# Reordering the start and the end of an attention kernel: one-pass maxima, two query copies, and the last tile's output by quarters of heads

## The chip, the cores and the metric

The kernel runs on one core of one Trainium2 chip. Its time is device microseconds (us) of one execution. A core has five engines, each with its own instruction stream: TensorE (PE in the rows; its weight loads are PEld), VectorE (DVE), ScalarE (ACT), GpSimd (POOL) and SyncE (SP), which here only issues DMAs. They meet at semaphores.

## The reference

One attention block with 2 batches, 2048 positions, width 512 and 16 heads of 64. Keys and values are shared by all heads. Cut to what matters:

```python
xn = layernorm(x, g_in)
q = (xn @ Wq).reshape(b, n, H, DH).transpose(0, 2, 1, 3) * scale
k, v = split(xn @ Wkv)               # one key/value head for all 16 heads
k, v = concat([nk, k]), concat([nv, v])   # a null key and value ahead
sim = einsum('bhid,bjd->bhij', q, k) + concat([null_bias, attn_bias])
sim = where(causal or mask, -max, sim)
attn = softmax(sim)
out = einsum('bhij,bjd->bhid', attn, v).transpose(...).reshape(b, n, INNER)
return x + layernorm(out @ Wo, g_out)
```

## The kernel before, in words

The 2048 queries are cut into 16 tiles of 128, both batches together. A *row* is one head of one batch of one tile: 32 rows a tile, 512 in all. Tile t has (t+1)*128 keys, so rows grow from 128 to 2048 keys. For a row TensorE makes the scores (`scores`, into `sp`), VectorE adds the bias and takes a row minimum (`add_bias`, into `ps`), ScalarE takes the exponential (`exp`), TensorE transposes (`turn_p`, into `tp`), ScalarE and VectorE split the result into a high and a low f16 half (`p_high`, `p_low`), and TensorE multiplies by the values (`times_v`, into `op`). From tile 8 on, the first 512 keys of a row go another way: GpSimd splits them (`split`) and a DMA transposes them (`turn_row`). A row of tile 15 so has four steps.

All f32 products are made of three f16 matmuls (high by high, high by low, low by high). A program in Python writes the instructions of each engine in a fixed order: `steps` lists parts of rows, and `beside[step]` puts side work of the neighbouring tiles beside them. Side work comes in units: `x` (transpose of the normalised input), `q`, `k`, `v` (projections of the next tile), `att` (transpose of the attended values of the tile before) and `out` (the product with Wo). `number` gives each unit its place, `tp` its buffer. Each engine obeys its own order, and a wait at the head of an engine's order stops all that stands behind it.

**The start (the prologue).** SyncE loads x of tile 0, Wkv, four pieces of Wq, four of Wo. ScalarE's queue loads the small operands, g_out among them, and the mask. GpSimd makes the identity and fills one partition of `qb` with a constant (L476, 8192 elements of one partition). VectorE takes the moments of x (`moments_x`), waits for all five small loads and for Wkv, multiplies Wkv by g_in (L955), and takes a maximum and a minimum of each weight (L942, L943, L962, L963), each a pass of its own. GpSimd reduces them over the partitions (`over_partitions`). VectorE then normalises x, splits its transpose, takes the moments of the next x tile, which it waits for, and only then works out the scales (`scales`, L947 to L988). With them ScalarE writes the high halves of the weights and VectorE the low ones (`weights_low`, L934). GpSimd makes the four products of Wq with the null key (L589) in that time. After its low halves VectorE reduces these products (L1002), splits Wv, writes the mask row of `k2` (L1022), and takes the low halves of the queries, keys and values of tile 0. The copy of the high halves of the queries into `qb` is one DMA (L806) behind all eight `q` units. The maxima of Wo are taken beside the rows of tile 0 (`wo_maxes`), again a maximum and a minimum each.

**The end.** The last tile's `att` and `out` units (`EPILOGUE`) stand behind all rows. `att` unit i there is one half of the heads of one batch, so the first one waits for all the heads. Before it GpSimd normalises the last four heads (`denominators`, `normalise`) and then finishes the rows of tile 14 (`rows_out`). The four `att` units follow each other, then four `out` units of 24 matmuls of 256 columns; behind two of them VectorE normalises the rows of one batch (`last_rows`), and one DMA stores both.

## Time and profile before

| what | value |
|---|---|
| median of 3 runs (1967.0 to 1968.88) | 1968.76 us |
| the profiled execution's own time | 1971.22 us |
| its span, first to last instruction | 1969.5 us |
| PE busy | 1749.6 us (89%) |
| DVE busy | 1660.6 us (84%) |
| ACT busy | 1410.2 us (72%) |
| POOL busy | 894.3 us (45%) |
| mean granted TensorE clock | 0.984 |

The shares are averages over the whole span. In the page's 40 slices of 49 us the busy tenths of PE start `0789997888...` and end `...8999995`, and the granted clock starts `9889999` and ends `98`: the first slice has hardly any TensorE work and the last has half of it. The span is the time from the first to the last instruction; 1.7 us of the execution lie around it.

### The profile page before, as it was taken

What the parts mean: (1) busy time and instruction counts of PE and PEld (TensorE: products, weight loads), DVE (VectorE), ACT (ScalarE), POOL (GpSimd) and SP (SyncE); (2) the same over time, 40 slices, a digit from 0 to 9 for tenths busy, and PEclk for the clock granted to TensorE, in tenths of its full rate; (3) what the DMA queues carried; (4) which work ended last, traced back from release to release, by engine and by line L of the source; (5) the groups of instructions that cost most, each with busy time, mean ns of one, the idle gap of its engine ahead of it and who ended that gap; (6) DMA issues with size and microseconds to landing.
All of it is one profiled execution on the core that took longest, in us unless ns stands there. A gap on an engine that the chain in (4) does not pass through costs nothing.

```text
span 1969.5 us, 60418 instructions
## 1 busy us (share of the span) xinstructions
PE 1749.6 (89%) x22976; PEld 1381.5 (70%) x22976; DVE 1660.6 (84%) x4353; ACT 1410.2 (72%) x3085; POOL 894.3 (45%) x1264
## 2 busy tenths in 40 slices
PE   0789997888899898998989999998999998999995
PEld 0568886777777776776767767766766776776774
DVE  6888887788888978888888888888899888989993
ACT  1487876676777767777777777777777777778772
POOL 4054433232323117676665665554554454445443
PEclk9889999999999999999999999999999999999998
DMA  3123332222323317788767777767558565666751
GB/s 119 38 71 96 89 104 80 70 94 82 101 79 98 94 51 159 171 169 183 156 173 168 168 162 165 156 162 131 151 148 180 147 136 153 153 157 169 156 131 46
DMA packets 324736, 251.97 MB, mean 128 GB/s; under 512 B 276193, under 2 KB 282849, under 8 KB 321378
## 3 DMA queue, kind: packets, MB, share of 16 engines
q1 hardware_dynamic: 322448, 239.39, 50.0%
q10 hardware_dynamic: 2002, 8.73, 2.3%
q8 instruction: 184, 3.01, 0.6%
q14 instruction: 102, 0.84, 0.1%
HBM read 164.18 MB, written 8.39 MB: 88 GB/s over the span
## 4 chain that ended last, share of the span: by engine, by line
PE 58%; DVE 19%; issue 10%; ACT 8%; POOL 2%; DMA 2%; DVEq 0%; POOLq 0%; ACTq 0%
PE tp L639 15%; PE tp L727 13%; PE sp L715 8%; DVE ps L1147 8%; PE sp L717 8%; PE op L751 5%; PE op L755 4%; PE op L753 4%; DVE ptl L934 3%; ACT ps L843 2%; DVE qa L934 2%; DMA pt<-hl 2%; ACT pth L797 2%; ACT qa L797 1%; DVE atl L934 1%
## 5 line engine op out<-in xcount | busy, mean ns | idle before, releaser
L797 ACT ACTIVATE pth<-tp 128x512 f16<-128x512 f32 (+3 forms) x1024 | 525.1, 516 | 294.7 <-PE tp L727 286.6
L934 DVE SCALAR_TENSOR_TENSOR ptl<-tp,pth 128x512 f16<-128x512 f32 (+3 forms) x1024 | 599.1, 586 | 4.9 <-ACT pth L797 4.8
L727 PE MATMUL tp<-ident,ps 128*128 128x128 f32 x3328 | 552.3, 279 | 46.0 <-DVE ptl L934 35.5
L1147 DVE CUSTOM_DVE_ANT_0 ps<-sp,bs,rowmin 128x512 f32<-128x512 f32 (+3 forms) x768 | 496.0, 646 | 89.9 <-PE sp L717 63.2
L715 PE MATMUL sp<-k,qa 128*128 128x512 f16 (+3 forms) x1280 | 449.0, 351 | 75.4 <-DVE rowmin L1147 72.4
L717 PE MATMUL sp<-k,qb 65*128 65x512 f16 (+3 forms) x1280 | 450.2, 352 | 0.0
L727 PEld LDWEIGHTS tp<-ident,ps 128*128 128x128 f32 x3328 | 381.0, 142 | 62.6 <-DVE ptl L934 44.9
L843 ACT ACTIVATE ps<-ps,lifted 128x1152 f32<-128x1152 f32 (+7 forms) x256 | 417.4, 1631 | 8.3
L751 PEld LDWEIGHTS op<-v,pth 128*128 128x128 f16 x3328 | 309.2, 98 | 157.4 <-DVE ptl L934 77.0
L751 PE MATMUL op<-v,pth 128*128 128x64 f16 x3328 | 402.9, 194 | 0.8 <-DVE ptl L934 0.7
L755 PE MATMUL op<-v,ptl 128*128 128x64 f16 x3328 | 399.5, 193 | 0.0
L753 PE MATMUL op<-v,pth 128*128 128x64 f16 x3328 | 398.8, 193 | 0.0
L1147 DVE CUSTOM_DVE_ANT_0 ps<-sp,bs,nsn 128x512 f32<-128x512 f32 (+3 forms) x512 | 355.3, 694 | 51.1 <-PE sp L717 29.2
L572 POOL CAST hl<-ps 128x512 f16<-128x512 f32 x256 | 156.7, 612 | 503.1 <-ACT ps L843 499.8
L753 PEld LDWEIGHTS op<-v,pth 128*128 128x128 f16 x3328 | 303.4, 98 | 82.4 <-issue 1.4
L573 POOL TENSOR_TENSOR hl<-ps,hl 128x512 f16<-128x512 f32 x256 | 297.8, 1163 | 21.1
L755 PEld LDWEIGHTS op<-v,ptl 128*128 128x128 f16 x3328 | 300.9, 98 | 0.0
L715 PEld LDWEIGHTS sp<-k,qa 128*128 128x128 f16 x1280 | 127.2, 99 | 110.9 <-DVE rowmin L1147 104.6
L843 ACT ACTIVATE ps<-ps,rowmin 128x128 f32<-128x128 f32 (+7 forms) x256 | 198.1, 774 | 3.3 <-DVE rowmin L1147 3.3
L639 PE MATMUL tp<-xth,wqh 128*128 128x256 f16 x512 | 143.4, 280 | 25.4 <-DVE wql L934 20.8
L497 POOL TENSOR_SCALAR_AFFINE_SELECT bs<-bs 128x128 f32<-128x128 f32 x256 | 77.6, 307 | 181.5 <-DMA bs<-in_fside_16xSxS 178.3
L934 DVE SCALAR_TENSOR_TENSOR qa<-tp,qa 64x256 f16<-64x256 f32 x256 | 108.3, 423 | 60.7 <-ACT qa L797 56.9
(129 smaller groups left out, 3229.8 us busy)
## 6 DMA issues: line engine op xcount, KB each, us to landing
bs<-in_fside_16xSxS SPq DMA_DIRECT2D x16, 1024.0 KB, 6.1
bs<-in_fside_16xSxS SPq DMA_DIRECT2D x16, 960.0 KB, 5.4
bs<-in_fside_16xSxS SPq DMA_DIRECT2D x16, 896.0 KB, 4.9
bs<-in_fside_16xSxS SPq DMA_DIRECT2D x16, 832.0 KB, 5.1
bs<-in_fside_16xSxS SPq DMA_DIRECT2D x16, 768.0 KB, 4.7
bs<-in_fside_16xSxS SPq DMA_DIRECT2D x16, 704.0 KB, 4.6
bs<-in_fside_16xSxS SPq DMA_DIRECT2D x16, 640.0 KB, 4.6
bs<-in_fside_16xSxS SPq DMA_DIRECT2D x16, 576.0 KB, 4.6
```

Of the source, the lines that this page charges most:

```text
L573: nc.gpsimd.tensor_tensor(low, p, high, ALU.subtract).then_inc(split_ready, 1)
L639: ins = nc.tensor.matmul(dst, a, m, start=i == 0, stop=i == len(pairs) - 1, skip_group_check=True)
L715: nc.tensor.matmul(dst, qa[:, t % 2, h, b, :], k1[:, b, a:e], start=True, stop=False, skip_group_check=True)
L717: nc.tensor.matmul(dst, qb[0:DH + 1, t % 2, h, b, :], k2[0:DH + 1, b, a:e], start=False, stop=True, skip_group_check=True).then_inc(scores ...
L727: ins = nc.tensor.transpose(tp[:, unit_slot(n), i * P:(i + 1) * P], ps[:, row % ROWS, kb * P:(kb + 1) * P], ident[:, :])
L751: nc.tensor.matmul(dst, ph[:, a], v[:, kb, b, 0, :], start=at == 0 and i == 0, stop=False, skip_group_check=True)
L753: nc.tensor.matmul(dst, ph[:, a], v[:, kb, b, 1, :], start=False, stop=False, skip_group_check=True)
L755: ins = nc.tensor.matmul(dst, pl[:, a], v[:, kb, b, 0, :], start=False, stop=last and kb == keys(step)[-1], skip_group_check=True)
L797: return nc.scalar.activation(dst, src, ACT.Copy, scale=scale)
L843: nc.scalar.activation(ps[:, row % ROWS, 0:(t + 1) * P], ps[:, row % ROWS, 0:(t + 1) * P], ACT.Exp, bias=most, scale=-1.0, accum_out=rsum[ ...
L934: return nc.vector.scalar_tensor_tensor(out=dst, in0=src, scalar=scale, in1=hi_half, op0=ALU.mult, op1=ALU.subtract)
L1147: nc.vector.tensor_tensor_reduce(ps[:, row % ROWS, a:e], sp[:, q % SP, 0:e - a], bias_row(t, h, a, e), -1.0, least, ALU.add, ALU.min, rowm ...
```

## The change

It does six things.

1. SyncE loads Wq ahead of Wkv; the mask and the null key are loaded first on ScalarE's queue, and g_out has a semaphore of its own that only its users wait for.
2. `largest` and the maxima of Wq take one pass with the absolute value in place of a maximum and a minimum; Wq's come first.
3. The constant of `qb` is filled by VectorE (not GpSimd) at its start, and the mask row is written there too. GpSimd makes three of the null-key products ahead of the first reduction over partitions, and the fourth behind the root.
4. `scales` stands before the low halves of x; the moments of the next x tile stand behind unit `q` 5. Wq's high and low halves are made by halves of the columns, and TensorE starts units `q` 0 to 3 with the first. The null-key reductions stand between the low halves of the first queries. The queries of tile 0 are copied to `qb` in two DMAs, heads 0 to 7 behind unit `q` 3.
5. `att` unit i is a quarter of the heads (4 i to 4 i + 3) of both batches, in all tiles. In the last tile `att` 0 and 1 stand beside rows 505 and 506. The `att` and `out` units of tile 14 are placed in rows 9 to 23 of tile 15 in place of rows 10 to 31; its normalisation (`norm_y`, `rows_out`) moves ahead of the last rows.
6. The last tile's `out` is summed over all 512 columns in one bank for each batch (`last_out`), four of eight column blocks of batch 1 beside the last rows, in a scores buffer that is free by then. The last four heads are normalised on VectorE (`last_heads`), the sum is normalised straight from PSUM (`last_rows`), and each batch is stored by a DMA of its own.

The core of the diff:

```diff
@@ sync
-            eng.dma_start(wkv32, wkv.rearrange("(c p) n -> p c n", p=P)).then_inc(wkv_in, 16)
             for c in range(C):
                 eng.dma_start(wq32[:, c, :], wq[c * P:(c + 1) * P, :]).then_inc(wq_in[c], 16)
+            eng.dma_start(wkv32, wkv.rearrange("(c p) n -> p c n", p=P)).then_inc(wkv_in, 16)
...
-            eng.wait_ge(weights_ready, 1)
+            eng.wait_ge(weights_ready, 2)
             eng.wait_ge(product_ready, C)
...
+            for b in range(B):
+                eng.wait_ge(y_ready, B * (QT - 1) + b + 1)
+                eng.dma_start(out[b, (QT - 1) * P:QT * P, :], xin[:, b, :]).then_inc(y_out, 16)
@@ gpsimd
-            link(nc.gpsimd.memset(qb[DH:DH + 1, :, :, :, :], MASK_ONE))
...
+            for c in range(C - 1):
+                null_product(c)
             over_partitions(1, 0, 14)
...
+            eng.wait_ge(root_ready, 1)
+            null_product(C - 1)
+            over_partitions(2, 14, 16)
             x_std(1)
-            over_partitions(2, 14, 16)
...
+                    if t == QT - 1 and r == STEPS - 4:
+                        y_std(t - 1)
+                    if t == QT - 1 and r == STEPS - 2:
+                        rows_out(t - 1)
...
             denominators(QT - 1, TURNS - 1)
-            normalise(QT - 1, TURNS - 1)
-            rows_out(QT - 2)
@@ units
-            start_at = first_step[STEPS * t + (0 if t + 1 < QT else 10)]
-            end_at = first_step[STEPS * t + STEPS - (3 if t < APART_FROM else 1)]
+            start_at = first_step[STEPS * t + (0 if t + 1 < QT else 9)]
+            end_at = first_step[STEPS * t + (STEPS - (3 if t < APART_FROM else 1) if t + 1 < QT else 23)]
...
+        scored = max(step for step in pieces_at if pieces_at[step])
+        EARLY = {scored + 2 * k + 2: k for k in range(4)}
@@ tensor
+            def last_out(b, lo, hi):
+                ins = products(sp[:, last_sp, :] if b else tp[:, APART, :],
+                               [(a[:, b, c, :], w[:, c, :])
+                                for c in range(CO) for a, w in ((ath, woh), (ath, wol), (atl, woh))], 3 * lo, 3 * hi)
+                if hi == CO:
+                    ins.then_inc(last_full, 1)
...
+                if step in EARLY:
+                    if EARLY[step] == 0:
+                        eng.wait_ge(biased, pieces[-2][3] + 1)
+                        eng.wait_ge(side_free, number[QT - 1, "att", 1] + 1)
+                    last_out(1, EARLY[step], EARLY[step] + 1)
+            other(QT - 1, "att", 2, 0, COST["att"])
+            eng.wait_ge(side_free, number[QT - 1, "att", 2] + 1)
+            last_out(0, 0, 6)
+            last_out(1, 4, 6)
+            eng.wait_ge(unit_free, units)
+            other(QT - 1, "att", 3, 0, COST["att"])
+            eng.wait_ge(side_free, number[QT - 1, "att", 3] + 1)
+            for b in range(B):
+                last_out(b, 6, CO)
@@ scalar
                     exp(next_row)
                     next_row += 1
+                    if next_row == ROWS_ALL:
+                        null_weights(QT - 1, TURNS - 1)
@@ vector
             def largest(k, a):
-                nc.vector.tensor_reduce(maxes[:, k:k + 1], a, mybir.AxisListType.XY, ALU.max)
-                return nc.vector.tensor_reduce(maxes[:, k + 1:k + 2], a, mybir.AxisListType.XY, ALU.min)
+                return nc.vector.tensor_reduce(maxes[:, k:k + 1], a, mybir.AxisListType.XY, ALU.max,
+                                               apply_absolute_value=True)
...
+            def last_heads(half):
+                heads = slice(H - 4 + 2 * half, H - 2 + 2 * half)
+                o, its = att[:, (QT - 1) % 2, :, heads, :], slice(2 * half, 2 * half + 2)
+                if half == 0:
+                    eng.wait_ge(normal_step, NORMAL_STEPS)
+                eng.wait_ge(o_out, ROWS_ALL // 4 - 1 + half)
+                link(nc.vector.tensor_tensor(o, o, nullv[:, :, its, :], ALU.add))
+                ins = nc.vector.tensor_tensor(o, o, den[:, :, its].unsqueeze(3).broadcast_to([P, B, 2, DH]), ALU.mult)
...
             def last_rows(b):
+                y32 = sp[:, last_sp, :] if b else tp[:, APART, :]
+                link(nc.vector.bn_stats(st[:, b, 0:6], y32))
+                link(nc.vector.bn_aggr(yst[:, b, :], st[:, b, 0:6]))
+                stand(eng, last_stats)
+                link(nc.vector.scalar_tensor_tensor(
+                    out=rows, in0=y32, scalar=yst[:, b, 0:1], in1=gout[:, :], op0=ALU.subtract, op1=ALU.mult))
                 eng.wait_ge(ystd_ready, QT + b)
...
+                nc.vector.scalar_tensor_tensor(out=rows, in0=rows, scalar=yst[:, b, 1:2], in1=xres[:, b, :],
+                                               op0=ALU.mult, op1=ALU.add).then_inc(y_ready, 1)
```

Three places show how the instructions move. The first is VectorE at the program's start: `hl` holds the maxima (the buffer of `maxes`), `bs` is Wq and `ps` Wkv, `sc` the scales. Before:

```order
L1049 BN_STATS st<-xin 128x6 [waits x_in]
...
L955 TENSOR_SCALAR ps<-ps,gcol 128x128 [waits wkv_in,small_in]
...
L962 TENSOR_REDUCE hl<-bs 128x1 [waits wq_in0]
L963 TENSOR_REDUCE hl<-bs 128x1
...
L1059 TENSOR_SCALAR xin<-xin,xst 128x512 [waits xstd_ready]
...
L934 SCALAR_TENSOR_TENSOR xtl<-tp,xth 128x4x128 [waits unit_high] x2
L1049 BN_STATS st<-xin 128x6 [waits x_in]
...
L947 TENSOR_REDUCE sc<-hl 128x1 [waits allmax_ready]
```

And now:

```order
L1247 MEMSET qb 1x8192
L1090 TENSOR_SCALAR k<-y 1x4096 [waits mask_in]
L1118 BN_STATS st<-xin 128x6 [waits x_in]
...
L1013 TENSOR_REDUCE hl<-bs 128x1 [waits wq_in0]
...
L1013 TENSOR_REDUCE hl<-bs 128x1 [waits wq_in3]
L1019 TENSOR_SCALAR ps<-ps,gcol 128x128 [waits wkv_in,small_in]
...
L1128 TENSOR_SCALAR xin<-xin,xst 128x512 [waits xstd_ready]
...
L1007 TENSOR_REDUCE sc<-hl 128x1 [waits allmax_ready]
...
L994 SCALAR_TENSOR_TENSOR xtl<-tp,xth 128x4x128 [waits unit_high] x2
```

The second pass of each maximum is gone, a fill and the mask row stand in front, and the moments of the next x tile no longer stand before the scales.

The second place is ScalarE over the last row: `lifted` and `ps` are its exponential, `pth` the high halves of the transposed rows, `pn` the null weights of the last four heads, `att` the attended values. Before:

```order
L843 ACTIVATE ps,rsum<-ps,lifted 128x2048 [waits lifts]
L797 ACTIVATE pth<-tp 128x512 [waits pv_done,unit_full] x4
L797 ACTIVATE y<-tp 128x256 [waits side_full,y_out]
L797 ACTIVATE pth<-tp 128x512 [waits pv_done,unit_full] x2
L831 ACTIVATE pn<-pn 128x2x4 [waits null_shift]
L797 ACTIVATE att<-op 128x128 [waits pv_done]
```

And now:

```order
L896 ACTIVATE ps,rsum<-ps,lifted 128x2048 [waits lifts]
L884 ACTIVATE pn<-pn 128x2x4 [waits null_shift]
L846 ACTIVATE pth<-tp 128x512 [waits pv_done,unit_full] x6
L846 ACTIVATE ath<-tp 128x2x256 [waits side_full]
L846 ACTIVATE att<-op 128x128 [waits pv_done]
```

The null weights, which wait for GpSimd, moved ahead of the last six high halves, and a unit of the output of tile 14 went from between them.

The third place is TensorE behind its last product with the values. Before (the 96 matmuls with `woh` and `wol` follow):

```order
L755 MATMUL op<-v,pt 128x64
L693 MATMUL tp<-ident,att 128x128 [waits att_ready,side_free]
L693 MATMUL tp<-ident,att 128x128 x3
...
L693 MATMUL tp<-ident,att 128x128 [waits side_free]
L693 MATMUL tp<-ident,att 128x128 x3
L639 MATMUL tp<-woh,ath 128x256 [waits side_free]
```

And now (18 and 6 matmuls of 512 columns stand between the two `att` units, 12 behind the second):

```order
L715 MATMUL tp<-ident,att 128x128 [waits att_ready,side_free]
L715 MATMUL tp<-ident,att 128x128 x3
L663 MATMUL tp<-woh,ath 128x512 [waits side_free]
...
L663 MATMUL sp<-woh,ath 128x512
...
L715 MATMUL tp<-ident,att 128x128 [waits att_ready,side_free,unit_free]
L715 MATMUL tp<-ident,att 128x128 x3
L663 MATMUL tp<-woh,ath 128x512 [waits side_free]
```

Two of the four transposed units and 12 of the 48 wide matmuls have gone ahead of this place, into the rows.

## Rows read from the trace of the kernel before

**Rows 1.** VectorE in order of time, 13 to 73 us: start, length, idle before it.
```profile
13.02 0.87 DVE L955 TENSOR_SCALAR ps<-ps,gcol 128x128 f32<-128x128 f32 x4 [6.48 <-DMA gout<-in_L_cond_g_out]
...
15.50 1.21 DVE L962 TENSOR_REDUCE hl<-bs 128x1 f32<-128x1024 f32 x1
...
24.71 1.00 DVE L1059 TENSOR_SCALAR xin<-xin,xst 128x512 f32<-128x512 f32 x2
...
30.85 0.69 DVE L1049 BATCH_NORM_STATS2 st<-xin 128x6 f32<-128x512 f32 x1 [2.15 <-DMA xin<-in_x]
...
32.47 0.13 DVE L947 TENSOR_REDUCE sc<-hl 128x1 f32<-128x8 f32 x1
...
34.46 2.23 DVE L984 TENSOR_SCALAR nv<-nv 128x64 f32<-128x64 f32 x1
...
36.99 1.98 DVE L988 TENSOR_SCALAR gq<-gcol,sc 128x4 f32<-128x4 f32 x1
40.19 7.82 DVE L934 SCALAR_TENSOR_TENSOR wql<-bs,gq,wqh 128x1024 f16<-128x1024 f32 x4 [1.22 <-ACT wqh L870]
...
56.90 2.28 DVE L1022 TENSOR_SCALAR k<-y 1x4096 f16<-1x4096 uint8 x1
59.20 3.53 DVE L934 SCALAR_TENSOR_TENSOR qa<-tp,qa 64x256 f16<-64x256 f32 x8
...
69.77 1.00 DVE L1059 TENSOR_SCALAR xin<-xin,xst 128x512 f32<-128x512 f32 x2
...
72.95 0.34 DVE L1147 CUSTOM_DVE_ANT_0 ps<-sp,bs,nsn 128x128 f32<-128x128 f32 x1
```

**Rows 2.** GpSimd in order of time, 0 to 75 us.
```profile
1.74 6.92 POOL L476 MEMSET qb<- 1x8192 f16 x1
...
34.30 10.23 POOL L589 TENSOR_TENSOR att<-bs,ps 128x1024 f32<-128x1024 f32 x4
```

**Rows 3.** The tile Wq (bs), 0 to 50 us: durations in ns, min/median/max.
```profile
L934 DVE SCALAR_TENSOR_TENSOR wql<-bs,gq,wqh x4: 1274/1710/3360, 40.2 to 46.7; 128x1024 f16<-128x1024 f32 x4
```

**Rows 4.** The chain that ended last, tile 0: start, length, what.
```profile
82.63 1.21 DVE hl L943
```

**Rows 5.** Busy us of each engine (instructions), granted clock, DMA share, GB/s.
```profile
90.00:107.00 17.00, 10.35 (x77) 7.69 (x76) 14.83 (x42) 7.66 (x27) 3.85 (x8) 0.71 0.05 15
...
124.00:150.00 26.00, 24.55 (x282) 21.70 (x278) 23.25 (x79) 23.08 (x84) 13.80 (x27) 1.00 0.37 102
...
1920.00:1932.00 12.00, 11.19 (x226) 10.17 (x225) 8.05 (x15) 9.18 (x18) 7.72 (x11) 1.00 0.38 59
1932.00:1945.00 13.00, 4.23 (x25) 2.70 (x21) 3.80 (x7) 2.83 (x6) 7.80 (x7) 0.69 0.25 81
```

**Rows 6.** ScalarE and GpSimd in order of time, 1905 to 1970 us.
```profile
1925.40 1.55 ACT L797 ACTIVATE pth<-tp 128x512 f16<-128x512 f32 x3
...
1927.49 0.20 POOL L509 TENSOR_TENSOR pn<-lifted,nsn 128x8 f32<-128x8 f32 x1
...
1935.48 1.26 POOL L558 TENSOR_TENSOR y<-y,gout 128x512 f32<-128x512 f32 x1
```

**Rows 7.** The chain that ended last, 1900 to 1970 us.
```profile
1917.02 0.22 PE sp L715
...
1931.39 0.20 PE op L751
...
1936.96 0.70 DVE atl L934
1937.71 1.13 PE tp L693 x4
...
1962.97 0.22 DVE yst L1112
...
1964.24 0.56 DVE xin L1059
...
1965.55 0.69 DVE xin L1080
```

203 lines of the change are left out of this document (122 added, 81 removed).

## The prediction

> **What bounds the kernel now.** I read the page first: TensorE is busy 89% of 1969.5 us, VectorE 84%, and only the first and the last slice of the 40 show an idle TensorE. The change touches the middle tiles only in which heads an `att` unit holds; each unit is still four transposes, one high and one low half, and waits for less than before. So I read the two ends.
>
> At the start the reader is to follow VectorE [rows 1]. It sits idle until 13.02 us, put down to the g_out load, then takes the maxima; those of Wq begin at 15.50 and the normalisation of x follows at 24.71, so a pass over 1024 columns takes some (24.71 - 15.50)/8 = 1.14 us, its 1.21 us row overlapping the next. The scales begin only at 32.47, because VectorE stood at the next x tile until 30.85. The scale of the queries is ready at 36.99 + 1.98 = 38.97, the low halves of Wq at 40.19 + 7.82 = 48.0, where TensorE starts the first query unit, and the first row's bias is added at 72.95.
>
> At the end the chain of waits [rows 7] shows TensorE's last product with the values at 1931.4 to 1931.6. From there the span runs 37.9 us more, one unit after the other, with the clock at 0.69 on average in 1932 to 1945 [rows 5].
>
> **The start, part by part.** The order of VectorE is now: fill, mask row, moments, maxima.
>
> The fill was GpSimd's, 6.92 us [rows 2]. On VectorE no row shows it. The mask row runs 4096 elements of one partition in 2.28 us [rows 1], which gives 4.6 for 8192; the reduction's 1.21 us for 1024 columns [rows 1] gives 9.7. These are my ends. I take 6.9, the row of the same instruction. The Trainium skill (VectorE: DVE Perf Modes, Zero memsets can be issued as uint32) says that a memset takes one cycle per element whatever the type, which at the page's 0.96 GHz is 8.5 us, an estimate; by it the start would be 1.6 us later. No VectorE row here is long enough to tell.
>
> VectorE begins at about 1, so the fill ends at 7.9, the mask row at 10.2 and the moments (30.85 to 32.47: 1.6 us a tile) at 11.8. GpSimd then takes the root, 1.3 us (1962.97 to 1964.24 is that path [rows 7]), until 13.1, and the three products at 10.23/4 = 2.56 us each [rows 2], until 20.8. I take Wq as landed by then: before, its last passes began before 24 and never waited. VectorE meanwhile does four single passes, 4 x 1.14 = 4.6, until 16.4, and the Wkv part: 13.02 to 15.50 was 2.5, less three small passes of about 0.8 together, 1.7, until 18.1. Its multiplications can stand for GpSimd's products: L984, 64 columns, took 2.23 us right behind the start of a product at 34.30, L988 with 4 columns 1.98 [rows 1, 2]. One such wait fits under GpSimd's 20.8; each further one costs up to 2.3. So the first reduction over partitions starts at 20.8, is done at about 21.4, and x is normalised beside it (1.0): the scales start near 21.8 in place of 32.47.
>
> From the scales to 38.97 were 6.5 us; only one product now runs there, so L988's wait of 1.8 goes: 4.7, at 26.5. The low halves of x come now, 1.3, at 27.8; then those of the first half of Wq, four of half of 1.27 us [rows 3], 2.6, with ScalarE ahead and GpSimd idle: 30.4. TensorE starts 17.6 us earlier than at 48.0.
>
> The rule of the skill (SBUF — State Buffer, Who interferes with whom) is that VectorE's tensor_scalar takes the port pair it shares with GpSimd whole, while a reduction never does. The trace agrees for the first: 2.23 us where a like row takes 0.2. It speaks for my placing of the waits and against the mixing of products with Wkv's multiplications.
>
> Behind it VectorE is the queue to the first row: second half of Wq 2.6, Wkv 0.9, sixteen query halves at 3.53/8 = 0.44, 7.1 [rows 1], four null reductions at 1.14, 4.6, their scaling 1.0, moments 1.6, keys 0.4, value scales and low halves 1.9, TensorE's value unit and ScalarE 1.6, values 0.5, then x of tile 1 up to the first bias 3.1 (as before, from 69.77 to 72.95 [rows 1]): 25.3, and 1 for a TensorE at the lower clock after its idle stretch. That is 56.7 in place of 72.95: **16 us earlier**. By the ends of the fill 14 to 18; with the port waits not hidden (three of 2.3) down to 7; if the maxima hid nothing of GpSimd, 20. The bias loads now wait for the second half of Wq, 33, and have over 20 us to land; the first query copy leaves behind unit 3 and has ten. GpSimd's order puts the diagonal of the first bias rows behind the moments at about 47; four of them take about 1 us, in time.
>
> **Tile 0.** Four passes over Wo fall away. The chain shows such a second pass four times, the first at 82.63 [rows 4], and VectorE was busy 14.83 of 17 us there [rows 5]: 4 x 1.14 = 4.6, between 0 and 4.6; I take **4**.
>
> **The end, part by part.** What stands behind the last product with the values, by TensorE: `att` 2, four transposes, 0.6 (half of the 1.13 that a unit took at the lower clock [rows 7], which is the upper end); high half under 0.6 [rows 6] and low half 0.7 [rows 7], 1.4 with the gaps; 24 wide matmuls at 0.216, the rate of the scores [rows 7], 5.2; `att` 3 with its halves, 2.0; 6 matmuls of batch 0, 1.3. That is 10.5, and batch 1's 1.3 runs beside VectorE. Batch 0 on VectorE: moments of 512 columns 0.7 [rows 1], the path by GpSimd 1.3 + 0.2, last row operation 0.7: 2.9, then batch 1 the same, 2.9. From the last operation, 1965.55 + 0.69, to the end of the span were 3.3. Sum 19.6 where 37.9 stood: 18.3 gone. GpSimd must be ready for `att` 3: it finishes tile 14's rows first, four at 1.26 [rows 6], behind the null shift at 1927.7 and two operations of 128x512 of the same size, 2.5: 1930.2. Then 5.0, and the denominators 1.3 (as one operation): 1936.5, and VectorE needs 1.6 (four small operations, estimated at half of its 0.7 with a link) for the last heads. TensorE comes to `att` 3 at 1931.6 + 0.6 + 1.4 + 5.2 = 1938.8, so 0.7 to spare.
>
> Against that stands what comes before. ScalarE's null weights now wait for GpSimd's null shift [rows 6], issued at 1927.49 and done at 1927.7, with six high halves queued behind, of which three ran at 1925.40: 2.3 us late, and VectorE's low halves, TensorE's transposes and products behind them. From that same path the unit of tile 14 goes (1.0 in ScalarE and VectorE). And 12 wide matmuls (2.6) and 8 transposes (0.9) come into the rows, TensorE busy 11.19 of 12 us there [rows 5] but waiting on ScalarE once the scores are out: I take 2 of 3.5, ends 0 and 3.5. Tile 14's units in fewer rows are the same work, 0. Together 2.3 - 1.0 + 2.0 = 3.3 later. The end gains 18.3 - 3.3 = **15 us**, between 10 and 18.
>
> **Sum.** 16 + 4 + 15 = 35. The profiled execution took 1971.22 (1969.5 and 1.7 around): 1936.2. It lies 2.5 over the median of the runs, so 1968.8 - 35 = **1934 us**. Its own range is 1928 to 1940.
>
> **The rivals.**
>
> *The ports and the fill eat half of the start.* VectorE's Wkv multiplications alternate with GpSimd's products, and the fill is as slow as a reduction. For: L984 and L988 each waited for one product [rows 1, 2]. Against: most of it lies under GpSimd's own 20.8. Start gain 16 - 2.8 - 4.6 = 9: 1941.
>
> *TensorE falls to its lower clock at the end.* Each wait of 1.4 us for `ath` and `atl` could bring it down. For: in 1932 to 1945 the clock was 0.69, and four transposes took 1.13 [rows 5, 7]. Against: it had been idle six us by then; now it is idle 1.4 at a time between dense stretches, as in 1920 to 1932 at 1.00. All 36 wide matmuls at double time cost 7.8: 1942.
>
> *The start is not on the path.* If the rows of tile 0 were held by loads, 16 would shrink to a few and only the end remain: 1968.8 - 15 - 4 = 1950. Against: the chain there goes by VectorE and TensorE.
>
> *Slower.* TensorE works in shorter bursts in the start and in tile 0, where the granted clock was already 0.71 in 90 to 107 us [rows 5]. If it does not come back to the higher level when tile 1 begins, each busy us costs another: 124 to 150 had 24.55 of 26 busy at 1.00 [rows 5]. It takes more than 35 us of such work at 1.2 GHz, some 1.4 of those stretches, to be slower; with two of them, 49 us, the time is 1983. Against: in tile 0 VectorE now has less to do, so TensorE waits less.
>
> *It doesn't do what it says*: early matmuls wait for `att` 1 and stall the rows. `att` 1's heads were ready 3 rows before; not given a place of its own.
>
> **How the numbers follow.** Forecast 0.58, ports 0.18, end clock 0.13, start not on the path 0.07, slower 0.04. The range from 1927 (fill at its low end and the early matmuls free, 5 to 7 us better) to 1945 leaves out the last two and a little below. A measurement here can tell 0.2%, about 4 us, from no change. All but the last case are faster by far; I leave 0.02 between: faster 0.95, same 0.02, slower 0.03.
>
> **What would show it.** The scales starting at 20 to 24 us, the first query matmul near 30, the first bias at 55 to 60. The fill's row between 4.6 and 9.7. No 1.21 us pass over Wo in pairs. ScalarE idle about 2 us ahead of its last null weights. From the last product with the values to the end 19 to 21 us. Wrong it would be if Wkv or Wq land after 18 us, if TensorE's last product with the values comes more than 5 us later in its tile, or if a stretch of tiles 1 to 14 differs by more than 2 us from before.

## The result and the profile after

The changed kernel takes 1948.74 us (median; 1946.87 to 1956.21 over six runs), the kernel before beside it on the same chip 1967.88 us (1965.03 to 1968.88). The ratio is 0.9913, 95% interval 0.9894 to 0.9933: 17 us faster by the ratio, 19 by the medians. Predicted were 1934 us and a range of 1927 to 1945, so it is faster as foreseen, but by half of the amount, and outside the range.

Four lines of the page of the profile after, the span and the busy time of each engine, then the busy tenths of TensorE and its granted clock in 40 slices:

```profile
span 1945.8 us, 60337 instructions
PE 1739.8 (89%) x22928; PEld 1370.3 (70%) x22928; DVE 1653.9 (85%) x4346; ACT 1409.3 (72%) x3085; POOL 880.9 (45%) x1261
PE   1699997888889998998988989999999998999997
PEclk9799999999999999999999999999999999999999
```

The span was 1969.5, so 23.7 us are gone in the two profiled executions. The last slice is now 7 tenths busy (5 before) and its clock digit is 9 (8 before), which is the end's gain. The first slice still shows only 1 tenth: the start has hardly moved. To place the rest, find ScalarE's first exponential of each tile. Its rows name the width, so a tile is easy to find. Of after, the first rows of tiles 0, 1 and 4 and the last row:

```profile
69.93 0.40 ACT L896 ACTIVATE ps<-ps,rowmin 128x128 f32<-128x128 f32 x1 [1.03 <-DVE rowmin L1234]
...
114.86 0.55 ACT L896 ACTIVATE ps<-ps,rowmin 128x256 f32<-128x256 f32 x1
...
295.69 0.82 ACT L896 ACTIVATE ps<-ps,rowmin 128x640 f32<-128x640 f32 x1
...
1916.24 2.01 ACT L896 ACTIVATE ps<-ps,lifted 128x2048 f32<-128x2048 f32 x1
```

The same rows of before:

```profile
73.34 0.40 ACT L843 ACTIVATE ps<-ps,rowmin 128x128 f32<-128x128 f32 x1 [1.13 <-DVE rowmin L1147]
...
124.13 0.54 ACT L843 ACTIVATE ps<-ps,rowmin 128x256 f32<-128x256 f32 x1
...
297.12 0.82 ACT L843 ACTIVATE ps<-ps,rowmin 128x640 f32<-128x640 f32 x1
...
1923.39 2.00 ACT L843 ACTIVATE ps<-ps,lifted 128x2048 f32<-128x2048 f32 x1
```

Their differences are the stages:

| stage | before | after | difference | predicted |
|---|---|---|---|---|
| start, to the first exponential | 73.3 | 69.9 | -3.4 | -16 |
| tile 0 | 50.8 | 44.9 | -5.9 | -4 |
| tiles 1 to 3 | 173.0 | 180.8 | +7.8 | 0 |
| tiles 4 to 15, to the last exponential | 1626.3 | 1620.6 | -5.7 | 0 |
| last exponential to the end | 46.1 | 29.6 | -16.5 | -15 |

Of the 5.7 in the fourth row, 4.2 are one tile, tile 12, which took 164.8 us in this execution of before and 160.6 in that of after. It took 160.5 and 160.6 in the two runs below that have one half of the change each, and 162.0 to 162.4 in seven of the others, so no part of the change can be named for it. It is most of why the spans differ by more (23.7) than the medians (19). So two things have to be explained: 13 us missing at the start, and 8 us lost in tiles 1 to 3, where nothing was to happen.

**The start.** VectorE after, in order of time (start, length, row, idle before it and what ended it):

```profile
2.76 6.88 DVE L1247 MEMSET qb<- 1x8192 f16 x1 [1.74 <-issue]
...
13.59 4.56 DVE L1013 TENSOR_REDUCE hl<-bs 128x1 f32<-128x1024 f32 x4
18.08 4.24 DVE L1019 TENSOR_SCALAR ps<-ps,gcol 128x128 f32<-128x128 f32 x4
...
23.25 0.17 DVE L1024 TENSOR_TENSOR hl<-hl,gcol 128x8 f32<-128x8 f32 x1
...
27.87 0.16 DVE L1007 TENSOR_REDUCE sc<-hl 128x1 f32<-128x8 f32 x1 [3.54 <-POOL hl L596]
...
28.85 0.21 DVE L1037 TENSOR_SCALAR sc<-sc 128x1 f32<-128x1 f32 x1
...
36.00 0.16 DVE L1045 RECIPROCAL sc<-sc 128x1 f32<-128x1 f32 x1 [5.91 <-POOL sc L611]
...
36.39 2.02 DVE L1047 TENSOR_SCALAR gq<-gcol,sc 128x4 f32<-128x4 f32 x1
...
39.52 5.38 DVE L994 SCALAR_TENSOR_TENSOR wql<-bs,gq,wqh 128x512 f16<-128x512 f32 x8
...
69.54 0.34 DVE L1234 CUSTOM_DVE_ANT_0 ps<-sp,bs,nsn 128x128 f32<-128x128 f32 x1
```

VectorE waits twice for GpSimd: 3.54 us for the reduction over partitions (L596) and 5.91 for the root (L611). GpSimd in the same stretch:

```profile
14.89 6.95 POOL L602 TENSOR_TENSOR att<-bs,ps 128x1024 f32<-128x1024 f32 x3
27.39 0.44 POOL L596 PARTITION_ALL_REDUCE hl<-hl  x1 [5.55 <-issue]
35.38 0.59 POOL L611 TENSOR_TENSOR sc<-sc,powers 128x1 f32<-128x1 f32 x1 [7.54 <-issue]
36.05 2.34 POOL L602 TENSOR_TENSOR att<-bs,ps 128x1024 f32<-128x1024 f32 x1
```

Read the brackets: "issue" means that GpSimd waited for nothing that the profile shows. The maxima were there at 23.4 (L1024) and the square at 29.1 (L1037), and still the reduction started 5.55 us behind the last product, and the root 7.54 behind the reduction. The order of this engine's instructions has a row without operands at each of these places. GpSimd of after, the products, the first reduction, the root and the fourth product:

```order
L602 TENSOR_TENSOR att<-bs,ps 128x1024 x3
L596 ISA
L596 ISA hl<-hl 128x14
L611 ISA
L611 TENSOR_TENSOR sc<-sc,powers 128x1
L602 TENSOR_TENSOR att<-bs,ps 128x1024
```

Such a row stands wherever a reduction over partitions follows an ordinary instruction, or an ordinary one follows it; an affine select behind a reduction has none, and the row then comes with the next ordinary instruction. The order of before has the same rows around its reductions. There the idle time lay under other waits, for the maxima and for the next x tile, and its brackets name VectorE. These are GpSimd's rows of before around its first and its third reduction:

```profile
24.93 0.82 POOL L578 PARTITION_ALL_REDUCE hl<-hl  x1 [15.12 <-DVE hl L965]
33.72 0.60 POOL L583 TENSOR_TENSOR sc<-sc,powers 128x1 f32<-128x1 f32 x1 [7.97 <-DVE sc L978]
...
95.58 0.39 POOL L578 PARTITION_ALL_REDUCE hl<-hl  x1 [8.38 <-DVE hl L943]
95.85 0.64 POOL L497 TENSOR_SCALAR_AFFINE_SELECT bs<-bs 128x128 f32<-128x128 f32 x2
103.68 0.19 POOL L525 TENSOR_TENSOR den<-pn,rsum 128x8 f32<-128x8 f32 x1 [7.19 <-issue]
```

The last row, 7.19 us of "issue", was there to be read before the prediction. An affine select directly behind the reduction (95.85) has no such gap.

**Tiles 1 to 3.** TensorE's waits of after, 168 to 230 us (who waited for whom: us in total, times, longest):

```profile
PE tp L663 <- DVE atl L994: 2.1, 1, 2.1
```

It stands in tiles 1, 2 and 3 once each (2.1, 2.1, 1.9), and before has no such wait in these tiles. L663 is the product with Wo: the first `out` unit waits for the low half of the `att` unit that stands directly ahead of it. By the tile `atl` from 115 to 296 us:

```profile
who waited for it (us, times):
...
  PE tp L663: 6.0, 3
```

**The end.** The chain that ended last, of after:

```profile
1926.97 0.48 PE tp L715 x4
1927.48 0.61 ACT ath L846
1928.11 0.70 DVE atl L994
...
1928.86 4.06 PE tp L663 x18
...
1934.21 0.45 PE tp L715 x4
...
1936.06 1.48 PE tp L663 x6
...
1942.57 0.75 DVE xin L1167
```

From the last product with the values (1926.97) to the end are 18.8 us; before they were 37.9 [rows 7]. Against [rows 5], the last stretch is dense and at full clock:

```profile
1927.00:1940.00 13.00, 9.00 (x44) 4.07 (x42) 4.94 (x11) 1.53 (x4) 3.23 (x5) 1.00 0.26 82
```

### The profile page after: what moved, and what is told of

Read it like the earlier page. It is cut to its first block, busy times and chain, and to the rows that moved or that the text cites. A ratio compares the mean times of both kernels' runs of the same rounds, so it can differ in the third digit from the quotient of the medians.

```text
span 1945.8 us, 60337 instructions
## 1 busy us (share of the span) xinstructions
PE 1739.8 (89%) x22928; PEld 1370.3 (70%) x22928; DVE 1653.9 (85%) x4346; ACT 1409.3 (72%) x3085; POOL 880.9 (45%) x1261
## 4 chain that ended last, share of the span: by engine, by line
PE 58%; DVE 21%; issue 9%; ACT 8%; DMA 2%; POOL 2%; DVEq 0%; POOLq 0%; ACTq 0%
PE tp L663 15%; PE tp L758 13%; DVE ps L1234 9%; PE sp L746 9%; PE sp L748 8%; PE op L782 5%; PE op L786 4%; PE op L784 4%; DVE ptl L994 4%; ACT ps L896 3%; DVE qa L994 3%; ACT pth L846 2%; DVE atl L994 1%; ACT qa L846 1%; DMA pt<-hl 1%
## 5 line engine op out<-in xcount | busy, mean ns | idle before, releaser
L663 PE MATMUL tp<-xth,wqh 128*128 128x256 f16 x512 | 142.0, 277 | 16.7 <-DVE wql L994 16.4
```

What stands on the lines that cost most here:

```text
L663: ins = nc.tensor.matmul(dst, a, m, start=i == 0, stop=i == len(pairs) - 1, skip_group_check=True)
```

## The experiments

All ratios are to the kernel before, run beside on the same chip; intervals are 95%.

### The change in two halves

`e1_start_only` has parts 1 to 4 of the change and the old end and old `att` units; `e2_end_only` has parts 5 and 6 and the old start.

> The changed start with the end as it was. Theory: GpSimd reloads its code when it goes from its ordinary instructions to the reduction over partitions and back, and the new order lays these loads (5.5 and 7.5 us idle in the profile of the changed kernel) on the path; so the start gains only the 3.4 us read at the first bias (72.95 to 69.5), and tile 0 about 4 more by the passes over Wo: 6 to 8 us under the kernel before, some 1961. Rival: what was gained between the first bias and the last tile is the end's doing or the clock's; then 3 to 4 us only, 1965.

Measured: 1959.41 us, ratio 0.9958 (0.9941 to 0.9975), against 0.9913 for the whole change: near the 1961 expected. First bias 69.06.

> The changed end with the start as it was. Theory: both ends add up; from the last exponential to the end of the span 29.5 us in place of 46.1, so 16 to 17 us under the kernel before, some 1951.5, and first bias at 72.9. Rival: the tile 15 units put in fewer rows cost some us in the rows that the other part hid: then 13 or less.

Measured: 1958.73 us, ratio 0.9953 (0.9937 to 0.9968), so some 9 us, not 16. Its last exponential to the end is as short as after's (29.5 us). The first bias comes at 74.03 and not at 72.9, a small loss for which no run shows a cause. Most of the rest is lost in tiles 1 to 3, which take 179.4 us here, 173.0 in `e1_start_only` and 173.0 in before. TensorE's waits of `e2_end_only`, 168 to 230 us, where only the line numbers differ from after:

```profile
PE tp L656 <- DVE atl L971: 2.1, 1, 2.1
```

So the loss in the early tiles belongs to part 5, and it takes back more than a third of what the end gives (6.4 of 16.6 us).

### Which edit of part 5

`e5_att_old` keeps everything, but in tiles 0 to 14 an `att` unit is again half of the heads of one batch, as before:

```diff
+                elif kind == "att" and t < QT - 1:
+                    if i == 0 and lo == 0:
+                        eng.wait_ge(att_ready, TURNS * (t + 1))
+                    rows = att[:, t % 2, :, :, :].rearrange("p b h d -> p (b h d)")
...
-                    if i == 0 and lo == 0:
-                        eng.wait_ge(is_free(t, "att", TURNS - 1), number[t, "att", TURNS - 1] + 1)
+                    if lo == 0:
+                        eng.wait_ge(is_free(t, "att", 2 * b + 1), number[t, "att", 2 * b + 1] + 1)
```

> The changed kernel with the `att` units of tiles 0 to 14 as before (half of the heads of one batch each), and the first `out` unit of a batch waiting for the two units of its own batch; the last tile as changed. Theory: with quarters the first `out` unit needs the low half of `att` 3, which stands right ahead of it; TensorE waited 2.1, 2.1 and 1.9 us there in tiles 1, 2 and 3. These waits go: the stretch from tile 1's to tile 4's first exponential gets 6 to 7 us shorter (180.8 to about 174), the time 5 to 6 us. Tile 4, 1.6 us shorter with quarters, may give that back. Rival: the transposed and split tiles themselves are slower by their new strides; that would be undone here too, so the next run tells them apart.

Measured: 1942.7 us, 0.9882 (0.9868 to 0.9897); tiles 1 to 3 take 173.0 us again. `e6_v_between` keeps the quarters and puts another unit between the last of them and the first `out`:

```diff
-            ("k", 0), ("att", 0), ("v", 0), ("att", 1), ("att", 2), ("att", 3), ("out", 0), ("out", 1), ("out", 2),
+            ("k", 0), ("att", 0), ("att", 1), ("att", 2), ("att", 3), ("v", 0), ("out", 0), ("out", 1), ("out", 2),
```

> The changed kernel, quarters kept in all tiles, with unit `v` of the next tile placed between `att` 3 and the first `out` unit. Theory (wait for the unit just ahead): the 24 small matmuls of `v` and its step cover the wait; tiles 1 to 3 get 4 to 6 us shorter. Rival (strides, or the number of units waited for): nothing changes, 180 to 181 us from tile 1's to tile 4's first exponential.

Measured: 1940.31 us, 0.9872 (0.9856 to 0.9889); tiles 1 to 3 take 173.4 us. In both runs TensorE's waits for `atl` ahead of `out` in these tiles are gone. `e6_v_between` keeps the quarters and their strides, so slower strides, the rival, are ruled out. Tile 4 takes 100.9 us here and 103.4 with the old halves, but between 100.5 and 103.2 in the runs with quarters and 102.4 in before, so no gain or loss of tile 4 is shown. With quarters of heads every `out` unit needs all four `att` units; with the old halves the first two needed only the first two. That dependence and the missing distance are the 7 us. One moved unit gives them back: 6 to 8 us of the total in either run, against the changed kernel.

### The start: the root, and GpSimd's idle time

`e3_root_act` takes the root on ScalarE:

```diff
-            eng.wait_ge(square_ready, 1)
-            nc.gpsimd.tensor_tensor(sc[:, 2:3], sc[:, 1:2], powers[:, 0:1], ALU.pow).then_inc(root_ready, 1)
-            eng.wait_ge(root_ready, 1)
             null_product(C - 1)
...
+                eng.wait_ge(square_ready, 1)
+                nc.scalar.activation(sc[:, 2:3], sc[:, 1:2], ACT.Sqrt).then_inc(root_ready, 1)
```

> The changed kernel with the square root of the query scale taken by ScalarE (a table load of about 1.3 us and 0.3) in place of GpSimd, so that no GpSimd instruction stands between the first reduction over partitions and the scales. Theory (code reload): the root came 6.3 us after its input was ready; it now comes some 2 us after it, the wait for the port at gq (2.0) may go, TensorE starts its first query unit 5 to 7 us earlier and the first bias comes 4 to 7 us earlier (63 to 65). Rival: the 6.3 us belong to the reduction itself, whose result VectorE reads before its end; then the fourth product stands as late, but the scales still come earlier, so the start tells the same: the two differ in where GpSimd next works, at 35 by the reload, at once by the rival.

Measured: 1943.75 us, 0.9885 (0.9869 to 0.9902), first bias 63.57 in place of 69.54. The median is 5.0 us under the changed kernel's, though the two intervals still touch. The 5.91 us of VectorE are gone. GpSimd's are not. Its row behind the reduction, and VectorE's scale of the queries and low halves of Wq, in `e3_root_act`:

```profile
35.21 2.69 POOL L602 TENSOR_TENSOR att<-bs,ps 128x1024 f32<-128x1024 f32 x1 [7.45 <-issue]
...
30.31 0.23 DVE L1046 TENSOR_SCALAR gq<-gcol,sc 128x4 f32<-128x4 f32 x1
31.64 7.47 DVE L993 SCALAR_TENSOR_TENSOR wql<-bs,gq,wqh 128x512 f16<-128x512 f32 x8
```

Wq had been there since 18 us, when the last of its maxima was taken, and nothing was waited for. So the idle time is GpSimd's own. `gq` takes 0.23 in place of 2.02, because no product runs beside it; the low halves take 7.47 in place of 5.38, because now one does.

`e13_two_reduce` is `e3_root_act` with the reduction cut in two, back to back:

```diff
-            over_partitions(1, 0, 14)
+            eng.wait_ge(maxes_ready, 1)
+            nc.gpsimd.partition_all_reduce(allmax[:, 0:8], maxes[:, 0:8], P, ABSMAX)
+            over_partitions(1, 8, 14)
```

> The root is on ScalarE, as in e3_root_act, and the first reduction over partitions is made in two, columns 0 to 8 and then 8 to 14, directly behind each other on GpSimd. Theory (what costs is the change from ordinary instructions to a reduction and back): the first of the two starts near 27.3 us as in e3_root_act, 5.5 idle behind the third product; the second starts within 1 us of it, and the fourth product again 7 to 7.7 us behind it. First bias 63.6 to 64.5 us (63.57 in e3_root_act). Rival (every reduction is followed by some 7 us in which GpSimd does nothing, whatever comes next): the second starts near 35, the scales behind it, first bias near 71 us, total 7 us more.

Measured, in a single execution: first bias 64.27, time 1943.24. GpSimd of `e13_two_reduce`:

```profile
27.73 0.39 POOL L609 PARTITION_ALL_REDUCE hl<-hl  x1 [5.89 <-issue]
28.03 0.52 POOL L596 PARTITION_ALL_REDUCE hl<-hl  x1
36.10 2.59 POOL L602 TENSOR_TENSOR att<-bs,ps 128x1024 f32<-128x1024 f32 x1 [7.56 <-issue]
```

The second reduction has no idle time, the ordinary instruction behind it has 7.56. It is the change of kind that costs, and not the reduction: 5.5 to 5.9 us into a reduction in eleven traces and 6.7 in `e11_start2`, 6.7 to 7.7 out of it. The Trainium skill (GPSIMD Engine Reference, Instruction dispatch) says that the first call to newly loaded code costs GpSimd about 6 us with no instruction to be seen in the profile. The gaps here are near that size but come back at every change, not only the first, and no run shows what happens in them.

### The start: what stands where on GpSimd

`e8_reduce_first` puts the reduction ahead of all four products:

```diff
-            for c in range(C - 1):
-                null_product(c)
             over_partitions(1, 0, 14)
...
-            eng.wait_ge(root_ready, 1)
-            null_product(C - 1)
+            for c in range(C):
+                null_product(c)
```

> The changed kernel with all four null-key products behind the root, as in the kernel before. Theory (code load of about 5.5 us ahead of the reduction and 7.5 behind it, started when GpSimd gets there): the load starts at 14.9, the reduction is done by about 21.5, the root comes near 29 in place of 35.4; the four products then stand beside the making of the weights and hold VectorE at the shared port for 3 to 5 us; first bias 2 to 5 us earlier (65 to 67). Rival (the reduction takes these times itself, or the waits are for something else than a load): reduction's result 4 us behind the maxima as before, root 7.5 behind the reduction; its start can't come before 24.

Measured: 1949.93 us, 0.9921 (0.9907 to 0.9936). The reduction is at 20.68 and the root at 28.93, 6.7 and 6.5 us earlier than after's, but the first exponential only 1.4 (2 to 5 were expected), and the total gains nothing. `e10_root_reduce` joins it with `e3_root_act`, so that no root stands on GpSimd at all:

> The changed kernel with the root on ScalarE and all four null-key products behind the first reduction. Theory: the code load ahead of the reduction (from 14.9) and the one behind it (7.5 us) both lie beside VectorE's work; reduction done at 21.2, scale of the queries near 24, TensorE's first query unit near 29 in place of 42.4, first bias 56 to 59 in place of 69.5: the 16 us of the prediction. With it 10 to 13 us less than the changed kernel. Rival: VectorE behind it is held by the products at the shared port (28.5 to 39), as the low halves of Wq took 10.5 us in place of 5.4 where all four ran beside them; then the first bias comes at 60 to 62.

Measured: 1944.33 us, 0.9892 (0.9877 to 0.9907), first bias 64.65: no better than `e3_root_act` (63.57) and later than both its theory and its rival had it, although the scale of the queries is there at 25.15, 5.2 us earlier, and TensorE begins its first query unit at 29.4, as the prediction had it. The reason is in two rows of `e10_root_reduce`, VectorE's low halves and GpSimd's products:

```profile
26.49 13.74 DVE L992 SCALAR_TENSOR_TENSOR wql<-bs,gq,wqh 128x512 f16<-128x512 f32 x8
...
28.85 10.83 POOL L602 TENSOR_TENSOR att<-bs,ps 128x1024 f32<-128x1024 f32 x4 [7.59 <-issue]
```

Eight low halves take 5.38 us alone, 7.47 beside one product, 10.53 in `e8_reduce_first`, where the last 6.7 us of the products ran beside them, and 13.74 beside four. Alone the products take 2.32 each, 9.3 for four. 5.4 and 9.3 are 14.7: the two engines hardly ran at the same time. The section that the prediction named speaks of this case too: an instruction of VectorE with two inputs in SBUF contends with one of GpSimd that reads SBUF (the Trainium skill, SBUF — State Buffer, Who interferes with whom). The traces agree (13.74 us in place of 5.38).

`e7_fill_pool` gives the fill back to GpSimd and leaves the mask row first on VectorE:

```diff
             eng.wait_ge(ident_ready, 1)
+            link(nc.gpsimd.memset(qb[DH:DH + 1, :, :, :, :], MASK_ONE))
+            eng.sem_inc(ones_ready, 1)
...
-            nc.vector.memset(qb[DH:DH + 1, :, :, :, :], MASK_ONE)
             mask_row()
```

> The changed kernel with the constant of `qb` filled by GpSimd at its start again, and not by VectorE. Theory: the fill (6.9 us) was first on VectorE's path: the moments of x come 5 to 7 us earlier, GpSimd's products start near 10 in place of 14.9, and the first reduction over partitions, held by its code load behind the products, comes 4 to 5 us earlier (23 in place of 27.4); the first bias 4 to 5 us earlier, 65. Rival: the landing of Wq (10 to 14 us) and Wkv takes the fill's place; then 1 to 3 us.

Measured: 1948.69 us, 0.9915 (0.99 to 0.993), the first exponential 1.4 us earlier. The size is the rival's (1 to 3 us), but the weights' landing is not the reason: the maxima of Wq run without a wait (12.46 to 17.0). The mask row, 2.28 us alone, stands and waits until the fill of GpSimd is done (GpSimd's row of `e7_fill_pool` first):

```profile
1.74 6.92 POOL L491 MEMSET qb<- 1x8192 f16 x1
...
2.38 8.42 DVE L1092 TENSOR_SCALAR k<-y 1x4096 f16<-1x4096 uint8 x1 [1.37 <-DMA y<-in_mask_BxS_bk]
```

`e11_start2` is `e10_root_reduce` with the fill on GpSimd and the mask row behind the moments.

> As the last one, with the constant of `qb` filled by GpSimd and the mask row written by VectorE behind the moments of x, so that it doesn't wait for the fill at the port (the mask row took 8.4 us there in place of 2.3). Theory: moments done at 6.5, mask row at 11, the maxima of Wq at 15.5, reduction at 18 in place of 20.7: 2.5 to 3 us earlier than the last one at the first bias. Rival: Wq and Wkv land too late; then no more than 1 us.

Measured: 1943.02 us, 0.9878 (0.9857 to 0.9899), first bias 62.01. The 2.6 us over `e10_root_reduce` are there in the trace; the totals alone don't tell the two apart. The expectation that the mask row would be clear of the fill failed: it starts at 6.74, takes 4.07 us and ends at 10.81. It ends there in `e12_all` (from 7.24) and `e15_all_product_dve` (from 6.81) too, and at 10.80 in `e7_fill_pool`, each time 2.1 to 2.2 us behind the fill's end at 8.66.

`e14_product_dve` is `e3_root_act` with the fourth product on VectorE, in its wait for the reduction:

```diff
             norm_x(0)
+            eng.wait_ge(nk_in, 16)
+            eng.wait_ge(product_ready, C - 1)
+            nc.vector.tensor_tensor(tmp[:, C - 1, :].rearrange("p (h d) -> p h d", d=DH),
+                                    wq32[:, C - 1, :].rearrange("p (h d) -> p h d", d=DH),
+                                    nk.unsqueeze(1).broadcast_to([P, H, DH]), ALU.mult).then_inc(product_ready, 1)
             scales()
```

> e3_root_act with the fourth product of Wq with the null key on VectorE, in the time in which it waits for the reduction (3.45 us idle there). Nothing ordinary stands behind GpSimd's reduction any more until the second reduction. Theory: the product, 1.2 to 2.5 us, fits into that wait, and the eight low halves of Wq take 5.4 us in place of 7.47, since no product of GpSimd runs beside them: first bias 61.5 us in place of 63.57, and the total 2 us under e3_root_act, near 1941 to 1942. Rival (the 7.47 us are not the product's doing): the low halves stay at 7.5, and nothing is gained.

Measured: 1942.96 us, 0.9888 (0.9869 to 0.9907), first bias 62.07. VectorE of `e14_product_dve`:

```profile
24.25 1.22 DVE L1252 TENSOR_TENSOR att<-bs,ps 128x1024 f32<-128x1024 f32 x1
27.80 0.16 DVE L1005 TENSOR_REDUCE sc<-hl 128x1 f32<-128x8 f32 x1 [2.33 <-POOL hl L596]
...
31.65 5.38 DVE L992 SCALAR_TENSOR_TENSOR wql<-bs,gq,wqh 128x512 f16<-128x512 f32 x8
```

The product is free and the low halves are back at 5.38: taking the one product away takes the 2.1 us away. That the extra time is the products' doing is shown. At the first bias 1.5 of the 2.1 arrive, and the total can't tell them.

### Tile 0 and the end

`e9_wo_two` takes each maximum of Wo again in two passes:

> The changed kernel with the maxima of Wo taken in two passes again, beside the rows of tile 0. Theory: the passes stand on the path in tile 0, and their removal is most of what tile 0 gained (50.8 to 45.0 us between its first exponential and tile 1's): tile 0 takes 49.5 us, 4.5 more, and the time is 4 to 5 us longer. Rival: tile 0 is shorter for another reason (the clock, or the order of the bias loads); then 0 to 2 us.

Measured: 1954.59 us, 0.9942 (0.9927 to 0.9957); tile 0 takes 50.0 us in place of 44.9. Over all traces it takes 50.0 to 50.8 with two passes (three runs) and 44.8 to 46.3 with one (fourteen), so the four passes are worth 4 to 6 us and explain most or all of the gain of tile 0.

`e4_null_late` puts the last null weights back behind the high halves:

```diff
-                    if next_row == ROWS_ALL:
-                        null_weights(QT - 1, TURNS - 1)
...
-                if row % BODY == BODY - 1 and at == per_row(tile_of(row)) - 1 and row < ROWS_ALL - 1:
+                if row % BODY == BODY - 1 and at == per_row(tile_of(row)) - 1:
```

> The changed kernel with ScalarE's null weights of the last four heads behind its last high halves again. Theory: the 2.2 us that ScalarE stood idle ahead of them go, and the last product with the values comes about 2 us earlier after the last exponential (10.4 to about 8.4 us); GpSimd takes the denominators only behind the rows of tile 14, so it doesn't mind: 1.5 to 2.2 us less in the span from the last exponential on. Rival: TensorE or the transposing DMA holds the last rows anyway; then nothing.

Measured: 1950.4 us, 0.9916 (0.9901 to 0.993). From the last exponential to the end its trace has 27.8 us, after's 29.6, so the 1.8 us are there; they are too few to be seen in the total, which is not lower.

### Together

`e12_all` joins `e11_start2`, `e6_v_between` and `e4_null_late`.

> All that helped together: root on ScalarE, products behind the reduction, fill on GpSimd and mask row behind the moments, null weights late, unit `v` between `att` 3 and `out` 0. If they add up: start 12 to 15 us, tiles 1 to 3 and tile 4 8, end 2: 22 to 25 us under the changed kernel (1948.7), 1924 to 1927. Rival: DVE-bound tile 0 or a lower clock there gives part of it back: 1930 or more.

Measured: 1932.61 us (1931.17 to 1933.54), 0.9832 (0.9817 to 0.9846), 16 us under the changed kernel and not 22 to 25. The first exponential comes 7.4 us earlier and not 12 to 15, tiles 1 to 3 give 7.4 and the end 1.8, which is the whole of the gain in the spans (16.6). The rival's slower tile 0 is not there (44.8 us): the start fell short, with the low halves taking 13.74 us beside the products. `e15_all_product_dve` goes back to three products ahead of the reduction and takes the fourth on VectorE, so that no product stands beside the low halves.

> e12_all, but with three products on GpSimd ahead of the reduction and the fourth on VectorE behind the normalisation of x, so that no product stands beside Wq's low halves. Theory: moments done near 11, products 11.7 to 18.7, 5.5 us until the reduction near 24.2, scale of the queries near 27.2 (22.4 in e12_all), but the low halves of Wq take 5.4 us in place of 13.74: they end near 34 in place of 37.5, first bias 58.4 us in place of 61.90, and the total near 1929. Rival (the wait ahead of the reduction and the port wait of Wkv's multiplications behind the products eat it): first bias 61 to 63 us, total 1932 to 1934.

Measured: 1928.29 us (1927.14 to 1931.64), 0.9808 (0.9793 to 0.9823), first bias 58.74. VectorE of `e15_all_product_dve`:

```profile
28.76 5.38 DVE L992 SCALAR_TENSOR_TENSOR wql<-bs,gq,wqh 128x512 f16<-128x512 f32 x8
...
58.74 0.34 DVE L1232 CUSTOM_DVE_ANT_0 ps<-sp,bs,nsn 128x128 f32<-128x128 f32 x1
```

The scale of the queries is 5 us later than in `e12_all`, and the first bias 3.2 us earlier: the shorter queue won. This is the best version, 20 us under the changed kernel. Against `e12_all` only the start is shown to be better; the two intervals touch, and the spans of the two profiled executions (1929.7 and 1929.2) don't differ.

## Why the prediction was wrong, point by point

**The start, 16 predicted, 3.4 measured: the step that failed is "So the first reduction over partitions starts at 20.8, is done at about 21.4".** It started at 27.39. Of the 6.6 us in between, VectorE's fill began 1.8 us later than "at about 1" and the whole queue with it; the three products took 6.95 and not 7.7, which gives 0.7 back; and 5.55 us, for which the sum had nothing, are the change of kind ahead of the reduction. The second failed step is "From the scales to 38.97 were 6.5 us; only one product now runs there, so L988's wait of 1.8 goes: 4.7". The scales took 10.5 us (27.87 to 38.4): 5.91 us of waiting for the root, behind the 7.54 of the change back, and 1.8 for the port, since the fourth product came out right behind the root and met exactly the operation that was to be relieved. The 4.7 also kept a wait that did go: L984 had stood 2.0 us of its 2.23 for a product, and the same operation takes 0.20 now. TensorE so began its first query unit 12 us late, at 42.4 and not at 30.4:

```profile
42.40 0.37 PE L663 MATMUL tp<-xth,wqh 128*128 128x256 f16 x1 [16.43 <-DVE wql L994]
```

`e3_root_act` and `e13_two_reduce` show the first cause, `e14_product_dve` and `e10_root_reduce` the port's part.

What was behind it held: the chain from TensorE's start to the first bias, 26.3 us predicted, took 27.1. And `e15_all_product_dve`, with both causes taken out of the way as far as they go, has the first bias at 58.74, 14.2 us earlier than before. The gain was there to be had, but not in this order.

**The price of the fill**, taken as 6.9 from the same instruction on GpSimd: 6.88. The Trainium skill's rule, as the prediction quotes it (VectorE: DVE Perf Modes, Zero memsets can be issued as uint32), gave an estimate of 8.5. The measurement decides against it for this shape.

**The port.** "One such wait fits under GpSimd's 20.8": Wkv's four multiplications took 4.24 us, 0.86 in `e8_reduce_first` without products beside them. These 3.4 us cost nothing here, as they were hidden, though under GpSimd's idle time and not its products. The rival that gave this the place of the loss (ports and fill, 1941) was right that the start would fall short, but for 1.8 us of the 12 only.

**The start is not on the path** (rival, 1950): the measured 1948.7 is close to its number, and that is chance. `e3_root_act` has the first bias 6.0 us earlier than after and the median 5.0 lower, `e14_product_dve` 7.5 earlier and 5.8 lower. The start is on the path.

**Tile 0, 4 predicted**: 5.9 measured, 5.1 of it the four passes by `e9_wo_two`, and 4 to 6 by all traces. Right: the passes were on the path with all or nearly all of their 4.6 us.

**The middle, costed at nothing: failed.** "The change touches the middle tiles only in which heads an `att` unit holds; each unit ... waits for less than before." That is true of the `att` units. I never asked who reads them. The first `out` unit now needs the last `att` unit, directly ahead of it on the same engine, and waits 2 us for ScalarE and VectorE in each of tiles 1 to 3: 6.0 us of waits and 6 to 8 us of time, by `e2_end_only`, `e5_att_old` and `e6_v_between`. My last sentence had "if a stretch of tiles 1 to 14 differs by more than 2 us" as a sign that I was wrong, and it was; no term stood for it in the sum.

**The end, 15 predicted**: 16.5. From the last product with the values 37.9 became 18.8 (19.6 predicted), and the stretch ahead of it grew from 8.2 to 10.7 us, 2.5 where 3.3 were counted. ScalarE is idle 2.24 us ahead of its last null weights, as foreseen, and `e4_null_late` gives 1.8 back. `att` 3 came 7.2 us behind `att` 2, as worked out, and GpSimd's denominators (1928.12) were long done, so the 0.7 us to spare were more. No piece of the 19.6 failed: up to batch 0's last product 10.6 us (10.5 predicted), VectorE 2.9 for each batch (2.9), and only the tail behind the last operation was shorter (2.5 in place of 3.3). Each was one row of before, one engine at a time. The early matmuls did not stall the rows of tile 15 either: from its first exponential to its last are 160.5 us, 160.4 before.

**The clock at the end** (rival, 1942) stayed at 1.00, at the 2.4 GHz level. **Slower** (0.04): in tile 0 the clock was 0.70 in 90 to 107 us, 1.00 in 107 to 124 and 0.97 in 124 to 150; it came back.

By the sum: 35 predicted; less 12.6 at the start, less 7.8 in the middle, 1.9 more in tile 0 and 1.5 more at the end make 18, which is the gain of the medians, 19, within what a measurement tells.

## What to carry to other kernels

Idle time with no releaser ("issue") on an engine that no one waits for is a price all the same: before moving work behind or ahead of such a place, look whether it returns at every change of the kind of instruction, and put it on the path in the sum. When a unit's contents are regrouped, list its readers and how far behind it the first of them stands; a producer that waits for less can have a reader that waits for more. Work moved onto an engine with a shared port isn't beside its neighbour: two rows that exclude each other are added, not laid over each other.

## What the runs showed of the hardware

- GpSimd is idle 5.5 to 5.9 us between an ordinary instruction and a reduction over partitions (5.55 in after, 5.47 in `e3_root_act`, 5.89 in `e13_two_reduce`; 6.66 in `e11_start2`), and 6.7 to 7.7 us between the reduction and the next ordinary one (7.54 and 7.04 in after, 7.19 in before, 6.68 in `e7_fill_pool`, 7.66 in `e8_reduce_first`). Two reductions in a row, and an affine select behind one, have no gap. In `e8_reduce_first` the gap ahead of the reduction lay nearly all under the wait for the maxima: GpSimd was free at 14.9, the maxima were there at 20.05, the reduction started at 20.68.
- VectorE's low halves (two inputs in SBUF) and GpSimd's two-input products took turns: 5.38, 7.47 and 13.74 us for the same eight instructions beside no, one and four products of 2.32 us.
- VectorE's uint8 to f16 multiplication of one partition waited for a fill of GpSimd that reads nothing: 8.42 us in place of 2.28, and 3.57 to 4.07 where it started later beside the same fill.
- A fill of 8192 f16 elements of one partition takes 6.88 us on VectorE and 6.92 on GpSimd.
